# New step lists for four engines of a two-layer transformer kernel, with 33 unsplit weight chunks and another order of the small loads

## The edit

The four lists of steps are replaced. At the start batch 0 now comes ahead of batch 1, in the loads of x, in the layer norm and in the transposes, and the dummies D come ahead of the transposes. The set WHOLE grows from 28 to 33 chunks. In the first MLP four hidden products are done a batch at a time (h). The loads of masks, context and bias rows are issued at other places between the weight chunks. Nothing of the arithmetic steps themselves is edited. The long lists are cut here.

```diff
 PE_ORDER = """
-Z.0.1.1 Z.0.1.0 D.100 Z.0.0.0 Z.0.0.1 D.102 D.103 q.0.0.1 q.0.0.3 q.0.0.2 q.0.0.0 K.0.1 K.0.0 K.0.3 K.0.2 V.0.0.1
-q.0.1.1 S.0.0 V.0.0.2 q.0.1.0 V.0.1.1 q.0.1.2 q.0.1.3 V.0.0.0 V.0.1.0 V.0.0.3 T.0.0.3 S.0.1 V.0.1.2 T.0.0.0 A.0.0.3
-K.1.3 K.1.1 T.0.0.1 T.0.0.2 V.0.1.3 A.0.0.1 A.0.0.0 A.0.0.2 K.1.2 O.0.0.1 O.0.0.0 T.0.1.0 T.0.1.1 T.0.1.3 O.0.0.2
-O.0.0.3 T.0.1.2 A.0.1.0 A.0.1.1 A.0.1.3 A.0.1.2 O.0.1.1 O.0.1.0 K.1.0 Z.1.0.1 Z.1.0.0 O.0.1.3 O.0.1.2 q.1.0.3
-q.1.0.2 q.1.0.0 q.1.0.1 V.1.1.0 Z.1.1.1 Z.1.1.0 S.1.0 V.1.0.1 q.1.1.0 q.1.1.1 q.1.1.2 q.1.1.3 V.1.0.2 T.1.0.0 S.1.1
-V.1.0.0 V.1.0.3 V.1.1.1 T.1.0.1 V.1.1.3 K.2.1 T.1.0.2 A.1.0.0 A.1.0.1 T.1.0.3 V.1.1.2 O.1.0.1 O.1.0.0 T.1.1.1
-O.1.1.3 K.2.0 Z.2.0.1 Z.2.0.0 K.2.3 Z.2.1.0 Z.2.1.1 K.2.2 H.0.10 H.0.9 H.0.4 H.0.14 H.0.2 H.0.13 H.0.6 H.0.0
...
+D.103 D.100 D.102 Z.0.0.1 Z.0.0.0 Z.0.1.0 Z.0.1.1 q.0.0.1 q.0.0.0 q.0.0.3 q.0.0.2 K.0.1 K.0.0 K.0.3 K.0.2 q.0.1.0
+q.0.1.1 S.0.0 V.0.0.0 q.0.1.2 q.0.1.3 V.0.0.3 V.0.0.1 V.0.0.2 V.0.1.3 V.0.1.2 S.0.1 V.0.1.0 T.0.0.0 T.0.0.3 V.0.1.1
+K.1.3 K.1.2 K.1.1 V.1.1.2 A.0.0.3 A.0.0.0 T.0.0.2 T.0.0.1 T.0.1.1 V.1.1.1 A.0.0.2 A.0.0.1 T.0.1.0 O.0.0.2 O.0.0.3
+A.0.1.0 A.0.1.1 O.0.0.0 O.0.0.1 K.1.0 T.0.1.2 T.0.1.3 O.0.1.0 A.0.1.2 A.0.1.3 O.0.1.1 Z.1.0.0 Z.1.0.1 O.0.1.3 O.0.1.2
+q.1.0.0 q.1.0.3 q.1.0.1 q.1.0.2 V.1.1.3 Z.1.1.1 Z.1.1.0 S.1.0 q.1.1.2 q.1.1.3 q.1.1.0 q.1.1.1 V.1.0.3 V.1.0.2 T.1.0.0
+S.1.1 V.1.0.0 V.1.0.1 T.1.0.3 K.2.2 K.2.1 T.1.0.2 V.1.1.0 T.1.0.1 A.1.0.3 A.1.0.2 A.1.0.0 T.1.1.3 O.1.0.2 A.1.0.1
+T.1.1.0 O.1.0.3 T.1.1.1 O.1.0.0 T.1.1.2 A.1.1.1 A.1.1.3 A.1.1.0 O.1.0.1 O.1.1.1 A.1.1.2 O.1.1.0 O.1.1.2 O.1.1.3
+Z.2.0.1 Z.2.0.0 K.2.0 K.2.3 Z.2.1.0 Z.2.1.1 h.0.0.14 h.0.0.15 h.0.1.14 h.0.1.15 H.0.2 H.0.1 H.0.13 H.0.9 H.0.6 H.0.5
...
 """
 ACT_ORDER = """
-cl cw EZ.0.0.0 EZ.0.1.1 rK.0.1 Eq.0.0.1 rK.0.0 rK.0.3 rK.0.2 rV.0.1 EK.0.0 EK.0.1 rV.0.2 rV.0.0 rV.0.3 EH.3 X.0.0.3
-X.0.0.0 Eq.0.1.1 X.0.0.1 CT.0.0.3 CV.0.0 X.0.0.2 CT.0.0.0 rO.0.3 X.0.1.1 X.0.1.3 CT.0.0.1 X.0.1.0 rO.0.2 EH.2 EH.1
-CH.0.0.1 X.0.1.2 CV.0.1 rK.1.0 rV.1.1 rV.1.2 CT.0.1.3 CT.0.1.1 CT.0.1.2 CA.0.1.0 rV.1.3 rV.1.0 rK.2.1 EZ.1.0.0
-rO.1.3 EK.1.0 rK.2.0 rO.1.2 Eq.1.0.1 ZN.1.1 rK.2.2 EZ.1.1.0 EZ.1.1.1 X.1.0.0 X.1.0.1 Eq.1.1.1 X.1.0.3 CT.1.0.0
...
+cl cw EZ.0.0.0 SH.0.0 EZ.0.1.0 SH.0.1 rK.0.1 rK.0.0 Eq.0.0.0 rK.0.3 Eq.0.0.1 rK.0.2 rV.0.0 rV.0.3 rV.0.1 rV.0.2 EK.0.0
+EK.0.1 X.0.0.0 rV.1.1 X.0.0.3 EH.1 X.0.0.1 EH.2 CV.0.0 X.0.0.2 CT.0.0.0 X.0.1.1 CT.0.0.3 rO.0.0 X.0.1.0 X.0.1.2 EK.1.1
+CT.0.0.2 rV.1.3 EH.0 CT.0.1.1 rO.0.1 CH.0.0.0 X.0.1.3 rK.2.1 CA.0.1.0 CH.0.1.0 CT.0.1.2 CT.0.1.3 EK.1.0 CA.0.1.1
+EZ.1.0.0 EZ.1.0.1 rV.1.0 Eq.1.0.0 Eq.1.0.1 EZ.1.1.1 X.1.0.0 X.1.0.3 Eq.1.1.1 Eq.1.1.0 X.1.0.2 CT.1.0.0 X.1.0.1
...
 """
 DVE_ORDER = """
-ST.0.1 ST.0.0 ZN.0.1 ZN.0.0 cw EZ.0.1.0 EZ.0.0.1 SH.0.1 SH.0.0 SL.0.1 SL.0.0 sK.0.1 sK.0.0 sK.0.3 sV.0.1 ms Eq.0.0.0
-sV.0.2 B.0.0.3 B.0.0.0 B.0.0.2 M.0.0.3 EH.0 M.0.0.0 sV.0.3 I.0.0.3 B.0.0.1 Eq.0.1.0 I.0.0.0 M.0.0.1 M.0.0.2 N.0.0.0
-B.0.1.3 I.0.0.1 B.0.1.1 B.0.1.2 M.0.1.1 I.0.0.2 B.0.1.0 N.0.0.2 M.0.1.3 I.0.1.1 M.0.1.0 EL.0 N.0.1.1 I.0.1.3
-CT.0.0.2 M.0.1.2 CA.0.0.0 CA.0.0.1 I.0.1.0 sO.0.3 N.0.1.3 EK.1.1 I.0.1.2 N.0.1.2 sK.1.0 EL.3 CT.0.1.0 RO.0.0 ST.1.0
...
+ST.0.0 ST.0.1 ZN.0.0 ZN.0.1 cw EZ.0.0.1 EZ.0.1.1 SL.0.0 SL.0.1 sK.0.1 sK.0.0 sK.0.2 sV.0.1 ms sV.0.2 Eq.0.1.0 B.0.0.0
+M.0.0.0 B.0.0.1 B.0.0.3 M.0.0.3 I.0.0.0 Eq.0.1.1 B.0.0.2 M.0.0.2 M.0.0.1 I.0.0.3 N.0.0.3 I.0.0.1 B.0.1.0 B.0.1.1
+M.0.1.1 I.0.0.2 B.0.1.3 B.0.1.2 sV.1.1 M.0.1.0 CV.0.1 M.0.1.2 I.0.1.1 N.0.1.1 M.0.1.3 I.0.1.0 sO.0.0 CT.0.0.1 CA.0.0.1
+CA.0.0.0 I.0.1.2 CT.0.1.0 CL.0.0.0 I.0.1.3 EL.0 EH.3 N.0.1.3 RO.0.0 CL.0.1.0 ST.1.0 ZN.1.0 sV.1.3 RO.0.1 ST.1.1 ZN.1.1
...
 """
 POOL_ORDER = """
-P.0.1 P.0.0 sK.0.2 sV.0.0 N.0.0.3 N.0.0.1 N.0.1.0 CL.0.0.1 sO.0.2 EL.2 BX.0.0 BX.0.1 P.1.0 sO.1.3 P.1.1 sO.1.2
-BX.1.0 sK.2.1 N.1.0.0 N.1.0.2 N.1.1.0 N.1.1.3 BX.1.1 CL.1.1.1 P.2.0 sH.0.14 P.2.1 sF.0.14 sF.0.6 HL.0.10 BX.2.0
-sH.0.15 HL.0.0 BX.2.1 sF.0.3 P.3.0 sO.2.3 P.3.1 N.2.0.3 BX.3.1 N.2.0.1 BX.3.0 N.2.1.1 P.4.0 P.4.1 HL.1.4 sH.1.1
-sH.1.7 BX.4.0 sF.1.10 sF.1.8 sF.1.3 BX.4.1 HL.1.5
+P.0.0 P.0.1 sK.0.3 sV.0.3 sV.0.0 N.0.0.0 N.0.0.1 EL.1 N.0.0.2 N.0.1.0 BX.0.0 N.0.1.2 sO.0.1 EL.3 EL.2 P.1.0 BX.1.0
+BX.0.1 sV.1.0 sK.2.1 P.1.1 BX.1.1 N.1.0.0 N.1.0.3 N.1.0.2 N.1.0.1 N.1.1.3 N.1.1.0 N.1.1.2 sH.0.1 sK.2.0 sK.2.3 P.2.0
+BX.2.0 P.2.1 SL.2.1 sH.0.5 BX.2.1 HL.0.0 sF.0.0 sF.0.5 HL.0.12 sH.0.7 P.3.0 BX.3.0 P.3.1 BX.3.1 sO.2.1 N.2.0.3 N.2.0.1
+N.2.0.0 N.2.1.1 N.2.1.0 N.2.1.3 P.4.0 sF.1.12 P.4.1 HL.1.2 BX.4.0 BX.4.1 sF.1.9 HL.1.9 HL.1.1 HL.1.10 HL.1.11 HL.1.3
 """
 WHOLE = """
-H.0.10 H.1.0 H.1.11 H.1.15 H.1.4 H.1.9 K.1.1 K.1.2 K.1.3 O.0.0 O.0.1 O.1.0 O.1.1 O.2.0 O.2.1 O.2.2 Q.0.0 Q.0.1 Q.0.2
-Q.0.3 Q.1.0 Q.1.1 Q.1.2 Q.1.3 Q.2.0 Q.2.1 Q.2.2 Q.2.3
+F.0.10 H.0.14 H.0.15 H.1.12 H.1.2 H.1.6 H.1.8 K.1.0 K.1.1 K.1.2 K.1.3 K.2.2 O.0.2 O.0.3 O.1.0 O.1.1 O.1.2 O.1.3 O.2.2
+O.2.3 Q.0.0 Q.0.1 Q.0.2 Q.0.3 Q.1.0 Q.1.1 Q.1.2 Q.1.3 Q.2.0 Q.2.1 Q.2.2 Q.2.3 V.1.2
 """
...
 BANK_LAG = {'S': 4, 'T': 0, 'G': 10}
-SP_FIRST = 'x1 x0 w0 w1 w2 w3 w4 w5 w6 w7 w8 w9 masks enc0 enc1'
-SP_LATER = {24: 'row0', 30: 'row1', 38: 'row2', 54: 'row4', 66: 'row3'}
+SP_FIRST = 'x0 x1 w0 w1 w2 w3 w4 w5 w6 w7 w8 w9 w10 w11 masks w12 w13 w14 w15 enc1 w16 enc0 w17 w18 row0'
+SP_LATER = {24: 'row1 row2', 36: 'row4', 77: 'row3'}
 DUMMIES = 9
```

More of the change, by code:

```diff
@@ L34 @@
-V.1.0.0 V.1.0.3 V.1.1.1 T.1.0.1 V.1.1.3 K.2.1 T.1.0.2 A.1.0.0 A.1.0.1 T.1.0.3 V.1.1.2 O.1.0.1 O.1.0.0 T.1.1.1
-A.1.0.3 A.1.0.2 T.1.1.0 T.1.1.3 T.1.1.2 A.1.1.1 A.1.1.0 A.1.1.3 A.1.1.2 O.1.0.3 O.1.0.2 O.1.1.0 O.1.1.1 O.1.1.2
-O.1.1.3 K.2.0 Z.2.0.1 Z.2.0.0 K.2.3 Z.2.1.0 Z.2.1.1 K.2.2 H.0.10 H.0.9 H.0.4 H.0.14 H.0.2 H.0.13 H.0.6 H.0.0
-F.0.0.10 H.0.5 F.0.1.14 F.0.1.9 H.0.7 F.0.1.10 H.0.3 F.0.0.9 F.0.0.14 F.0.0.6 H.0.8 F.0.1.13 H.0.15 H.0.1 F.0.0.5
-F.0.1.6 H.0.11 F.0.1.7 F.0.0.13 F.0.1.2 F.0.1.5 F.0.0.4 F.0.0.2 F.0.0.7 F.0.1.4 F.0.1.0 H.0.12 F.0.0.11 F.0.0.0
@@ L39 @@
[L39 to L43, removed]
@@ L44 @@
-H.1.14 F.1.1.0 h.1.1.15 H.1.6 H.1.8 H.1.5 F.1.0.0 F.1.1.9 H.1.1 H.1.13 F.1.0.2 F.1.0.4 F.1.0.14 F.1.1.2 F.1.1.4
-F.1.1.14 F.1.0.9 H.1.10 F.1.0.12 F.1.1.12 H.1.7 F.1.1.6 F.1.0.6 H.1.3 F.1.1.15 h.1.1.11 F.1.0.15 F.1.1.13 F.1.1.3
-F.1.0.13 F.1.0.7 F.1.1.1 F.1.1.8 F.1.0.10 F.1.0.3 F.1.0.1 F.1.1.10 F.1.1.7 F.1.1.11 F.1.1.5 F.1.0.8 F.1.0.11 F.1.0.5
+D.103 D.100 D.102 Z.0.0.1 Z.0.0.0 Z.0.1.0 Z.0.1.1 q.0.0.1 q.0.0.0 q.0.0.3 q.0.0.2 K.0.1 K.0.0 K.0.3 K.0.2 q.0.1.0
+q.0.1.1 S.0.0 V.0.0.0 q.0.1.2 q.0.1.3 V.0.0.3 V.0.0.1 V.0.0.2 V.0.1.3 V.0.1.2 S.0.1 V.0.1.0 T.0.0.0 T.0.0.3 V.0.1.1
@@ new lines @@
+Z.2.0.1 Z.2.0.0 K.2.0 K.2.3 Z.2.1.0 Z.2.1.1 h.0.0.14 h.0.0.15 h.0.1.14 h.0.1.15 H.0.2 H.0.1 H.0.13 H.0.9 H.0.6 H.0.5
+F.0.1.14 F.0.0.2 H.0.0 F.0.1.1 F.0.0.14 F.0.0.1 F.0.0.15 H.0.12 H.0.8 F.0.1.15 H.0.11 F.0.1.0 F.0.1.2 H.0.3 H.0.4
+F.0.0.0 F.0.1.13 H.0.10 H.0.7 F.0.1.9 F.0.0.9 F.0.0.13 F.0.0.10 F.0.1.6 F.0.0.6 F.0.0.5 F.0.0.12 F.0.1.5 F.0.0.8
+F.0.0.7 F.0.0.11 F.0.0.4 F.0.0.3 F.0.1.11 F.0.1.12 F.0.1.8 F.0.1.4 F.0.1.3 Z.3.0.0 Z.3.0.1 F.0.1.10 F.0.1.7 q.2.0.0
+q.2.0.1 q.2.0.2 q.2.0.3 Z.3.1.0 Z.3.1.1 S.2.0 q.2.1.0 q.2.1.2 q.2.1.3 q.2.1.1 V.2.0.0 V.2.0.2 S.2.1 V.2.1.1 T.2.0.2
@@ new lines @@
+V.2.1.0 T.2.0.3 V.2.1.3 V.2.0.3 V.2.0.1 V.2.1.2 T.2.0.1 T.2.0.0 A.2.0.2 A.2.0.3 A.2.0.1 T.2.1.1 T.2.1.0 O.2.0.3
+A.2.0.0 A.2.1.1 A.2.1.0 O.2.0.2 T.2.1.3 T.2.1.2 O.2.0.0 O.2.0.1 A.2.1.3 A.2.1.2 O.2.1.0 O.2.1.1 O.2.1.2 O.2.1.3
+Z.4.0.0 Z.4.0.1 h.1.0.8 h.1.0.12 h.1.0.2 Z.4.1.1 Z.4.1.0 h.1.0.6 h.1.1.6 h.1.1.12 h.1.1.2 h.1.1.8 H.1.4 H.1.9 H.1.1
+H.1.14 F.1.1.12 F.1.0.2 F.1.1.2 H.1.5 F.1.1.6 H.1.7 H.1.13 F.1.0.12 F.1.0.4 F.1.0.8 F.1.0.14 F.1.0.6 H.1.3 H.1.11
+F.1.1.4 F.1.1.14 H.1.10 F.1.0.9 F.1.0.7 F.1.1.9 F.1.1.5 F.1.1.7 F.1.1.8 F.1.0.5 F.1.0.1 H.1.0 H.1.15 F.1.1.10 F.1.1.1
@@ L47 @@
+F.1.1.13 F.1.0.15 F.1.0.10 F.1.0.13 F.1.0.3 F.1.1.15 F.1.1.0 F.1.1.11 F.1.0.0 F.1.1.3 F.1.0.11
 """
 ACT_ORDER = """
-cl cw EZ.0.0.0 EZ.0.1.1 rK.0.1 Eq.0.0.1 rK.0.0 rK.0.3 rK.0.2 rV.0.1 EK.0.0 EK.0.1 rV.0.2 rV.0.0 rV.0.3 EH.3 X.0.0.3
-X.0.0.0 Eq.0.1.1 X.0.0.1 CT.0.0.3 CV.0.0 X.0.0.2 CT.0.0.0 rO.0.3 X.0.1.1 X.0.1.3 CT.0.0.1 X.0.1.0 rO.0.2 EH.2 EH.1
-CH.0.0.1 X.0.1.2 CV.0.1 rK.1.0 rV.1.1 rV.1.2 CT.0.1.3 CT.0.1.1 CT.0.1.2 CA.0.1.0 rV.1.3 rV.1.0 rK.2.1 EZ.1.0.0
-rO.1.3 EK.1.0 rK.2.0 rO.1.2 Eq.1.0.1 ZN.1.1 rK.2.2 EZ.1.1.0 EZ.1.1.1 X.1.0.0 X.1.0.1 Eq.1.1.1 X.1.0.3 CT.1.0.0
```

38 lines of the change are left out of this document (23 added, 15 removed).

## The computation

```python
# layer 0: x, ctx are (16, 128, 512)
q, k, v = split(layernorm(x) @ w_qkv + b_qkv, 3)
x = x + merge(softmax(mask(q @ k.T / sqrt(32))) @ v) @ w_ao + b_ao
q = layernorm(x) @ w_q + b_q;  k, v = split(ctx @ w_kv + b_kv, 2)
x = x + merge(softmax(mask(q @ k.T / sqrt(32))) @ v) @ w_co + b_co
x = x + gelu(layernorm(x) @ w1 + b1) @ w2 + b2          # w1: 512 x 2048
# layer 1
q = layernorm(x) @ q_w + q_b;  k = ctx @ k_w + k_b;  v = ctx @ v_w + v_b
x = x + merge(softmax(mask(q @ k.T / sqrt(32))) @ v) @ cproj_w + cproj_b
x = x + gelu(layernorm(x) @ fc_w + fc_b) @ proj_w + proj_b
```

## Where the time went without the edit

| what | value |
|---|---|
| runs of the kernel before | 223.0, 224.1, 225.64 us; median 224.1 us |
| span of the profiled execution, slowest core (others 219.7 to 222.2) | 222.2 us |
| TensorE busy | 210.7 us (95%) |
| weight load of TensorE | 178.0 us (80%) |
| VectorE busy | 164.9 us (74%) |
| ScalarE busy | 136.2 us (61%) |
| GpSimd busy | 63.1 us (28%) |
| granted TensorE clock, slowest core | 1.00 in every stretch |
| DMA | 32.83 MB, mean 148 GB/s |
| roundings of a chunk on ScalarE (L625) | x84, 626 ns each |
| subtractions of a chunk on VectorE (L817), on GpSimd (L993) | x67, 779 ns; x17, 1372 ns |
| TensorE busy from 100 to 120 us (first MLP) | 18.83 of 20 us |
| two dummies at the full clock (9.69 us) | 0.87 us |
| ScalarE emptying two banks of first transposes (L693 x4, from 9.60 us) | 1.51 us |

### Profiler output for the unedited kernel

The page is one execution under the profiler, slowest core; times in us unless marked ns, Lnnn a source line. Parts: engine busy times, 40 slices in busy tenths (PEclk is TensorE's granted clock), DMA queues, the critical chain, the costliest instruction groups (busy, mean ns, idle before and its releaser), DMA issues.

```text
span 222.2 us, 4808 instructions; the slowest of 8 cores (219.7 to 222.2 us)
## 1 busy us (share of the span) xinstructions
PE 210.7 (95%) x1590; PEld 178.0 (80%) x1590; DVE 164.9 (74%) x484; ACT 136.2 (61%) x404; POOL 63.1 (28%) x61
## 2 busy tenths in 40 slices
...
GB/s 157 267 317 309 229 155 184 0 164 208 102 84 185 211 28 148 236 114 225 157 237 230 218 133 147 28 3 193 143 1 109 230 231 191 158 81 0 0 0 94
DMA packets 18599, 32.83 MB, mean 148 GB/s; under 512 B 2320, under 2 KB 3088, under 8 KB 18576
## 3 DMA queue, kind: packets, MB, share of 16 engines
...
## 4 chain that ended last, share of the span: by engine, by line
PE 61%; DVE 15%; ACT 13%; issue 5%; DMA 3%; POOL 2%; DVEq 0%; SPq 0%; ACTq 0%; POOLq 0%
PE banks L481 11%; ACT probs L657 8%; PE banks L498 7%; PE banks L499 7%; PE banks L500 7%; PE banks L489 6%; PE banks L485 6%; PE banks L487 6%; PE banks L606 4%; DMA w_raw<-in_weights 3%; PE banks L573 3%; DVE w_lo L817 2%; PE banks L495 2%; PE banks L508 2%; DVE probs L869 1%
## 5 line engine op out<-in xcount | busy, mean ns | idle before, releaser
L817 DVE TENSOR_TENSOR w_lo<-w_raw,w_hi 128x512 fp32r<-128x512 f32 x67 | 50.9, 779 | 13.2 <-ACT w_hi L625 13.2
L625 ACT ACTIVATE w_hi<-w_raw 128x512 fp32r<-128x512 f32 x84 | 48.5, 626 | 16.7 <-DMA w_raw<-in_weights 16.7
L993 POOL TENSOR_TENSOR w_lo<-w_raw,w_hi 128x512 fp32r<-128x512 f32 x17 | 23.2, 1372 | 59.8 <-ACT w_hi L625 59.8
L657 ACT ACTIVATE probs<-probs,mn 128x128 f32<-128x128 f32 x96 | 37.2, 396 | 3.4 <-DVE mn L869 3.3
L481 PEld LDWEIGHTS banks<-src,w_raw 128*128 128x128 f32 x280 | 33.5, 192 | 1.9 <-issue 0.5
L481 PE MATMUL banks<-src,w_raw 128*128 128x128 f32 (+1 forms) x280 | 34.5, 279 | 0.0
L498 PE MATMUL banks<-w_hi,h_hi 128*128 128x512 f32 x64 | 25.7, 401 | 1.7 <-ACT h_raw L721 1.2
L499 PE MATMUL banks<-w_lo,h_hi 128*128 128x512 f32 x64 | 25.1, 392 | 0.0
L500 PE MATMUL banks<-w_hi,h_lo 128*128 128x512 f32 x64 | 25.0, 390 | 0.0
L1001 POOL TENSOR_TENSOR probs<-probs,rsum 128x512 f32<-128x512 f32 x10 | 11.8, 1183 | 37.5 <-DVE rsum L878 37.3
L693 ACT ACTIVATE src<-banks,cols 128x128 f32<-128x128 f32 x22 | 8.7, 456 | 21.4 <-PE banks L508 21.4
...
## 6 DMA issues: line engine op xcount, KB each, us to landing
w_raw<-in_weights SPq DMA_DIRECT2D x112, 256.0 KB, 5.6
...
```

Of the source, the lines that this page charges most:

```text
L625: nc.scalar.activation(w_hi[:, W_SLOT[chunk], :], w_raw[:, RAW_SLOT[chunk], :], ACT.Copy)\
L657: e = nc.scalar.activation(part, part, ACT.Exp, bias=mn[:, t, j:j + 1], scale=-1.0, accum_out=sums[:, t, j:j + 1])
L817: nc.vector.tensor_tensor(w_lo[:, W_SLOT[chunk], :], w_raw[:, RAW_SLOT[chunk], :], w_hi[:, W_SLOT[chunk], :].bitcast(F32), ALU.subtract).t ...
L993: nc.gpsimd.tensor_tensor(w_lo[:, W_SLOT[chunk], :], w_raw[:, RAW_SLOT[chunk], :], w_hi[:, W_SLOT[chunk], :].bitcast(F32), ALU.subtract).t ...
```

## Measured

Run time went up by 1.4%.

The changed kernel takes 227.09 us (median of four runs, 225.97 to 227.74), the kernel before 224.61 us in the same comparison. The ratio is 1.0135, with a 95% interval of 1.0087 to 1.0183: slower by 1.35%, where 222.6 us was forecast. The time is the span of the slowest core plus 1.8 us in every run.

A forecast was written before the change was run, and what follows sets the result against it. The prediction took TensorE, busy for 210.7 of 222.2 us, to bound the kernel. Its terms, +2.0 +0.5 -3 -1 = -1.5 us on 224.1 us, gave 222.6 us, between 219.2 and 226.3 us.

The forecast's parts named there:

- The price on TensorE: Five more unsplit chunks, two of keys and three of row products, add 2.0 us of TensorE work.
- The later start: At the start, three dummies ahead of all transposes and a wait for ScalarE's evacuation delay the first query product some 0.5 us.
- The relief of the attention stages: Mostly between 20 and 100 us, less VectorE and ScalarE work gives back 3 us of TensorE's idle and hidden waits.
- the -1.5 us of the sum: Whole kernel: +2.0 +0.5 -3 -1 = -1.5 us on the 224.1 us measured before.
- The first MLP, 1 us shorter: In the first MLP, hidden products beginning a batch at a time take off 1 us.
- The unchanged tail: The tail keeps its shape, with no term in the sum; TensorE idled 3.4 us in the last 22 us before.
- The way to the other side: Attention waits only move within each batch's serial softmax chain, 2.5 us of costs stay: 226.5 us; over 1% slower given 0.24.

## Looking back

### Why the prediction was wrong

**Main cause.** The new lists put roundings of weight chunks that land late ahead of urgent steps of ScalarE. One (of chunk F.0.15, a weight of the first MLP's second product) stands before the evacuations of the layer norm ahead of the first MLP, one (of F.1.5) before a GELU and a hidden rounding of the second MLP. TensorE stood there for up to 3.3 us and 1.9 us. On three cores of the profiled execution the clock fell to half for 3.41 us at the first of these stops; by their mean clock 18 of 32 cores had one or two such stretches, in the kernel before 33 of 152. The slowest core sets the time, so 227.09 us came out. With these two roundings moved a few places back and all else of the change kept, 24 of the 24 cores read stayed at full clock and ended at 218.4 us in the mean instead of 221.8, and the one execution with all eight cores near full clock took 221.97 us. Moving only the first took its stop away on all eight cores and left the second, and the cores ended at 220.1 us in the mean.

**Why the chunks are late.** An unsplit chunk holds its raw slot until its last product, a split one only until its subtraction. The change leaves five chunks more unsplit, and of the output projection just before the first MLP all four instead of two (O.1.2 and O.1.3 are the new ones). The loads of the first MLP's weights stop for want of a free slot in both kernels, and go on at 81.6 us on the slowest core of the one before and 81.2 us of the changed one. But before that stop ten of these chunks had been issued in the kernel before, two of them into the slots of O.1.2 and O.1.3, and only eight in the changed one. There F.0.15 had to wait for the slot of O.1.2 until 84.0 us and landed at 89.8 us; and the new order uses it as the 49th chunk, where it was the 66th. With 16 slots instead of 14 ten chunks were issued ahead of the stop again and the changed kernel's cores ended at 218.0 us in the mean, 3.8 us earlier; the kernel before gained 0.8 us from the same slots. Leaving O.1.2 and O.1.3 unsplit in the kernel before, alone, cost 1.40% (228.26 us) and made a new stop of up to 3.0 us at the same place, though its cores at full clock lost 2.5 us too. That two unsplit chunks alone cost as much as the whole change fits with the rest of it: with both stops gone the changed kernel is 1.9 us faster than the 223.85 us of the kernel before, by one execution. What the other places of the small loads did was not run by itself.

**The price on TensorE, 2.0 us for five chunks: right by its parts.** An unsplit column chunk took 1.73 us after, two unsplit row pieces 1.88 us, as read before.

**The later start, 0.5 us: right, but hidden by luck.** The dummies now stand ahead of all transposes, and the first query product was to wait for ScalarE. In the median of the cores that product began at 9.8 us, 0.2 us earlier than before. But the start is set by something else as well: the starts of the dummies lie 0.43 us apart at first and 0.22 us later, and the pace changes at 4.3 to 7.3 us on the cores of the kernel before (median 5.8 us) and at 4.2 to 6.5 us on those of the changed one (median 4.7 us). Where it changes at the same time, the product begins 0.5 to 0.6 us later, as forecast: at 6.4 us on core 3 before and 6.5 us on core 5 after, the product began at 10.07 and 10.66 us, and at 5.6 us (core 1 before, core 7 after) at 9.73 and 10.22 us. The wait for ScalarE, 0.55 us where 0.75 us was set, is in the second of these rows (core 3 before, core 5 after):

```profile
10.07 0.68 PE L481 MATMUL banks<-src,w_raw 128*128 128x128 f32 x4
```

```profile
10.66 0.60 PE L479 MATMUL banks<-src,w_raw 128*128 128x128 f32 x3 [0.55 <-ACT src L691]
```

In the profiled executions with a rounding and a subtraction moved and with 16 slots, which begin with the same steps as the changed kernel, the product began at 10.6 and 10.3 us in the median, so the 9.8 us are not the change's own.

**The relief of the attention stages, 3 us: right in kind and too small.** The forecast gave back 3 us of waits where VectorE is loaded. TensorE's idle time between 40 and 60 us went from 2.7 us to nothing and VectorE's busy time from 18.55 to 11.92 us. Cross-attention ended 2.0 us earlier with about 2 us of unsplit work added and the start 0.2 us earlier, so by this estimate about 4 us came back where 3 were forecast. A core of the changed kernel at full clock ends at 219.0 us, 1.5 us before one of the kernel before (220.5 us). That this is just the -1.5 us of the sum is chance: the relief was larger than forecast and the first MLP was not shorter.

**The first MLP, 1 us shorter: the step that failed.** The forecast took 1 us off, because hidden products begin a batch at a time. It took 47.5 us from the last add of cross-attention to its own first add in the median of the cores instead of 46.9, and 50.4 to 51.3 us on the cores that lost the clock. With the rounding of F.0.15 moved back it took 46.2 us in the median, so most of the 1 us was there and the stop took more than that away. The forecast saw that hidden products came a batch at a time and not what they needed: loads, and ScalarE's place for them. It took the relief from splitting as free, and never asked until when an unsplit chunk keeps its slot.

**The unchanged tail: right for the last 22 us, and nothing was set for what stands ahead of them.** From 200 us on TensorE was idle for 3.5 us after and 3.4 us before. But the second MLP as a whole took 50.5 us instead of 48.8 in the median, with the second stop near 190 us; with 16 slots it took 49.1 us, with the two roundings moved 48.8 us. The way to the other side that was named (waits move within the softmax chain, 226.5 us, outside the range that was given) had a time near the measured one for a reason that did not occur.

**What the forecast left out altogether** is that a short stop can be paid twice. The stop of 2.5 us was followed by 32 matmuls that took 5.31 us instead of 3.67. The Trainium skill (TensorE: Matmul & The Clock Gate, Part 1: The HAM clock gate) describes a gate that passes half of the clock pulses once the engine has been idle. The trace agrees on the level, with a granted clock of 0.50 from 92 to 94 us and 1.00 again from 96 us on.
